# Two spectral convolution layers: the two halves of h are added before the transform over h, for even frequencies

## What was changed

For an even frequency the basis has the same value at h and h + 128, so the two halves of h can be added first. GpSimd does this addition, 2 x 512 elements per partition and step, into two buffers. The even frequencies (column groups 0 and 2) and the sum for frequency 0 then read the folded x; the odd ones (groups 1 and 3) read both halves as before. Each load of x is split into two parts by column. VectorE measures the first two batches before it works on the lists of modes, and GpSimd issues the lists' loads behind its first four additions. The folded buffers lie where z0 was and over constants that are loaded again at the stage's end; fw, the transposed result and the spectrum are reordered to suit.

```diff
 def load(b, wh):
-    for t in range(2):
-        s = 2 * wh + t
-        sp.dma_start(work_mem[:, 4096 * s:4096 * s + 4096], x_p[b, wh, t]).then_inc(x_in[s], 16)
+    for half in range(2):
+        for t in range(2):
+            s = 2 * wh + t
+            sp.dma_start(x_half[:, s, :, half, :],
+                         x_p[b, wh, t].rearrange("p (j h n) -> p j h n", j=2, h=2)[:, :, half, :]
+                         ).then_inc(x_in[2 * s + half], 16)
...
 @block.gpsimd
+    def fold(b, step, first=False):
+        wh, m = step // 4, step % 4
+        bk, before = step % 2, step // 2
+        if m % 2 == 0:
+            for t in range(2):
+                pool.wait_ge(x_in[2 * (2 * wh + t) + m // 2], 16 * (b + 1))
+        if not first or before > 0:
+            pool.wait_ge(z_ready[bk], 4 * b + before)
+        nc.gpsimd.tensor_tensor(folded[bk], x_fold[:, 2 * wh, :, m, :], x_fold[:, 2 * wh + 1, :, m, :],
+                                ALU.add).then_inc(fold_made[bk], 1)
...
 def over_h(b, step):
-    if m == 0:
-        for t in range(2):
-            pe.wait_ge(x_in[2 * wh + t], 16 * (b + 1))
+    pe.wait_ge(fold_made[bk], 4 * b + before + 1)
     if b > 0 or before > 0:
         pe.wait_ge(z_saved[bk], 4 * b + before)
     for t in range(2):
         for j in range(2):
             at = 2048 * j + 512 * m
-            for d in range(2):
-                rows = slice(64 * j + C * d, 64 * j + C * d + C)
-                nc.tensor.matmul(bank(bk)[rows], fh[:, t, d, :], x_flat[:, 2 * wh + t, at:at + 512],
-                                 start=(t == 0), stop=(t == 1))
+            if t == 0:
+                nc.tensor.matmul(bank(bk)[64 * j:64 * j + C], fh[:, 0, :], folded[bk][:, j, :],
+                                 start=True, stop=True)
+            nc.tensor.matmul(bank(bk)[64 * j + C:64 * j + 2 * C], fh[:, 1 + t, :],
+                             x_flat[:, 2 * wh + t, at:at + 512], start=(t == 0), stop=(t == 1))
...
     for d in range(4):
         row = 4 * step + d
-        for t in range(2):
-            for j in range(2):
-                at = 2048 * j + 512 * m + P * d
-                rows = slice(64 * j + C * t, 64 * j + C * t + C)
-                last = nc.tensor.matmul(bank(6)[rows, 0:P], hot[:, C - 1 - row:2 * C - 1 - row],
-                                        x_flat[:, 2 * wh + t, at:at + P],
-                                        start=(row == 0), stop=(row == C - 1))
+        for j in range(2):
+            last = nc.tensor.matmul(bank(6)[64 * j:64 * j + C, 0:P], hot[:, C - 1 - row:2 * C - 1 - row],
+                                    folded[bk][:, j, P * d:P * d + P],
+                                    start=(row == 0), stop=(row == C - 1))
     last.then_inc(z_ready[bk], 1)
...
 @block.vector
+    measure(0)
     dve.wait_ge(modes_in, 48)
     linked(dve, nc.vector.tensor_copy(mode_list, mode_list.bitcast(I32)))
...
-    with dve.Fori(0, pairs) as i:
-        for k in range(2):
-            for wh in range(2):
-                for t in range(2):
-                    dve.wait_ge(x_in[2 * wh + t], 16 * (2 * i + k + 1))
-                for g in range(NG):
-                    last = nc.vector.bn_stats(...)
-                last.then_inc(x_measured[wh], 1)
+    with dve.Fori(1, pairs) as i:
+        measure(i)
```

More of the change, by code:

```diff
@@ L61 @@
 _at = 0
-for _name, _n in (("fh", 2 * 2 * NF), ("hot", 2 * C - 1), ("fw", 2 * SLOT), ("fw0", WR * SLOT), ("turn", P), ("ones", P), ("diag", C), ("gp0", P), ("gpq", P),
-                  ("ident", P), ("fi", W), ("bh", H), ("eps", 1), ("minus", 1), ("even", 1), ("odd", 1)):
+for _name, _n in (("fh", 3 * NF), ("hot", 2 * C - 1), ("fw", 2 * SLOT), ("fw0", WR * SLOT), ("turn", P), ("ones", P),
+                  ("diag", C), ("even", 1), ("odd", 1), ("gp0", P), ("gpq", P), ("fi", W), ("bh", H), ("fold", 384),
+                  ("ident", P), ("eps", 1), ("minus", 1)):
     CONST[_name] = (_at, _n)
@@ L128, in constants @@
     h = p[:, None] + P * np.arange(2)[None]
-    kxs = ([8 * q + g for g in range(NGX) for q in range(NQ)] + [32])[1:]
-    ang = th * ((h[:, :, None] * np.array(kxs)) % H)
-    put("fh", np.stack([np.cos(ang), np.sin(ang)], 2))
+    kxs = np.array([([8 * q + g for g in range(par, NGX, 2) for q in range(NQ)] + [32])[1 - par:17 - par]
+                    for par in range(2)])
+    ang = th * ((h[:, :, None, None] * kxs) % H)
+    trig = np.concatenate([np.cos(ang), np.sin(ang)], 3)
+    put("fh", np.stack([trig[:, 0, 0], trig[:, 0, 1], trig[:, 1, 1]], 1))
     put("hot", np.broadcast_to(np.arange(2 * C - 1) == C - 1, (P, 2 * C - 1)))
@@ L140, in constants @@
     w0 = P * wh + 64 * (p // 64) + 16 * m + WR * d
-    put("fw0", over_ky(w0[:, None] + np.arange(WR)[None]))
+    put("fw0", over_ky(w0[:, None] + np.arange(WR)[None]) * (p % 64 < C)[:, None, None, None])
     turn = np.zeros((2, NY, 2, 2, 2, 2, 16))
@@ L222, in spectral_layers @@
         zt_flat = right_mem[:, 3072:7168].rearrange("p (n c) -> p n c", c=C)
-        z0 = right_mem[:, 7168:7296].rearrange("p (r c) -> p r c", c=C)
+        late, z0_at = CONST["gp0"][0], CONST["ident"][0] - P
+        z0 = ct[:, z0_at:z0_at + P].rearrange("p (r c) -> p r c", c=C)
+        x_fold = work_mem[:, :].rearrange("p (s j m n) -> p s j m n", s=4, j=2, m=4)
+        x_half = work_mem[:, :].rearrange("p (s j h n) -> p s j h n", s=4, j=2, h=2)
+        folded = [m.rearrange("p (j n) -> p j n", j=2) for m in (right_mem[:, 7168:8192], ct[:, late:late + 1024])]
         spread_w = stage_mem[:, :]
@@ L226, in spectral_layers @@
         mode_list, mode_disc = [spec_mem[:, 12288 + 2048 * k:12288 + 2048 * k + 2 * MODES] for k in range(2)]
-        fh = cst("fh").rearrange("p (t d f) -> p t d f", t=2, d=2)
+        fh = cst("fh").rearrange("p (k f) -> p k f", k=3)
         hot = cst("hot")
@@ L296, in spectral_layers @@
         modes_in = sem("modes_in")
-        x_in = [sem(f"x_in{n}") for n in range(4)]
+        late_in = sem("late_in")
+        x_in = [sem(f"x_in{n}") for n in range(8)]
+        fold_made = [sem(f"fold_made{n}") for n in range(2)]
         x_measured = [sem(f"x_measured{n}") for n in range(2)]
@@ L450, in _ @@
             def _(pool):
+                def fold(b, step, first=False):
[8 more added lines that the diff above has]
+                                            ALU.add).then_inc(fold_made[bk], 1)
                 nc.gpsimd.memset(spread_w[64:128, 0:C], 0.0).then_inc(sw_clear, 1)
+                pool.wait_ge(sw_clear, 1)
+                nc.gpsimd.memset(ct[:, z0_at:z0_at + P], 0.0).then_inc(sw_clear, 1)
+                for step in range(4):
+                    fold(0, step, True)
                 n = CONST["fw"][0]
-                pool.wait_ge(x_in[1], 16)
+                pool.dma_start(ct[:, n:late], const[:, n:late]).then_inc(consts_in, 16)
+                n = CONST["ident"][0]
                 pool.dma_start(ct[:, n:], const[:, n:]).then_inc(consts_in, 16)
@@ L457, in _ @@
                 pool.dma_start(mode_disc, disc.rearrange("u n -> (u n)").partition_broadcast(P)).then_inc(modes_in, 16)
+                for step in range(4, 8):
+                    fold(0, step, True)
+                with pool.Fori(1, B) as b:
+                    for step in range(8):
+                        fold(b, step)
+                for bk in range(2):
+                    pool.wait_ge(z_ready[bk], 4 * B)
+                n = CONST["fold"][0]
+                pool.dma_start(ct[:, late:n], const[:, late:n]).then_inc(late_in, 16)
             @block.tensor
@@ L473, in over_h @@
                             at = 2048 * j + 512 * m
-                            for d in range(2):
-                                rows = slice(64 * j + C * d, 64 * j + C * d + C)
-                                nc.tensor.matmul(bank(bk)[rows], fh[:, t, d, :], x_flat[:, 2 * wh + t, at:at + 512],
-                                                 start=(t == 0), stop=(t == 1))
+                            if t == 0:
[3 more added lines that the diff above has]
+                                             x_flat[:, 2 * wh + t, at:at + 512], start=(t == 0), stop=(t == 1))
                     if step == 0 and b > 0:
-                        pe.wait_ge(z0_saved, b)
+                        pe.wait_ge(z0_saved, 2 * b)
                     for d in range(4):
                         row = 4 * step + d
-                        for t in range(2):
-                            for j in range(2):
-                                at = 2048 * j + 512 * m + P * d
-                                rows = slice(64 * j + C * t, 64 * j + C * t + C)
-                                last = nc.tensor.matmul(bank(6)[rows, 0:P], hot[:, C - 1 - row:2 * C - 1 - row],
-                                                        x_flat[:, 2 * wh + t, at:at + P],
-                                                        start=(row == 0), stop=(row == C - 1))
+                        for j in range(2):
```

(43 more changed lines are left out.)

## The computation

```python
def reference(x, L0_w1, L0_w2, L1_w_re, L1_w_im, idx0, idx1):
    x = x + _L0_conv_ref(_gn(x), L0_w1, L0_w2)
    x = x + _L1_conv_ref(_gn(x), L1_w_re, L1_w_im, idx0, idx1)
    return x

def _L0_conv_ref(x, w1, w2):                       # M1 = M2 = 32
    x_ft = jnp.fft.rfftn(x, axes=(1, 2), norm='ortho')
    oc1 = jnp.einsum('bxyi,ioxy->bxyo', x_ft[:, :M1, :M2, :], w1)
    oc2 = jnp.einsum('bxyi,ioxy->bxyo', x_ft[:, -M1:, :M2, :], w2)
    ...                                            # placed in a zero spectrum
    return jnp.fft.irfftn(out_ft, s=spatial, axes=(1, 2), norm='ortho')

def _L1_conv_ref(x, w_re, w_im, idx0, idx1):       # frequencies within radius 16
    x_sel = jnp.fft.rfft2(x, axes=(-3, -2))[:, idx0, idx1, :]
    y_sel = jnp.einsum('bfi,fio->bfo', x_sel, (w_re + 1j * w_im))
    ...
    return jnp.fft.irfft2(y_fft, axes=(-3, -2))
```

## Where the time went without the edit

| | |
|---|---|
| time | 1447.03 us |
| profiled execution | 1454.12 us, its span 1452.3 us |
| TensorE matmul busy | 1337.4 us (92%) |
| VectorE busy | 786.3 us (54%) |
| ScalarE busy | 504.6 us (35%) |
| GpSimd busy | 223.3 us (15%) |
| a load of x in the first stage, 2,048 KB | 11.8 us from issue to landing (median of 64) |

### One profiled run, no edit

How to read it: one execution, slowest core, us unless ns; L and a number is a source line. 1 busy time by engine, 2 the same in 40 slices (tenths; PEclk the granted TensorE clock), 3 DMA queues, 4 the chain that set the end, 5 groups by cost and what they waited for, 6 DMA issues and landing times. The chain is left out here.

```text
span 1452.3 us, 36406 instructions
## 1 busy us (share of the span) xinstructions
PE 1337.4 (92%) x15792; PEld 800.1 (55%) x15792; DVE 786.3 (54%) x1020; ACT 504.6 (35%) x767; POOL 223.3 (15%) x361
## 2 busy tenths in 40 slices
PE   6499999999999996898657999999999999999995
PEld 3255555555555555888656655555555554545542
DVE  1856566655665645666675344554444545554543
ACT  1133333333333335777502332323223242323220
POOL 0000000000000003777712011102021111111000
PEclk9799999999999998999968999999999999999997
DMA  7566656665666562566265399999999999999997
GB/s 281 234 272 278 262 233 257 279 277 234 264 279 270 233 175 45 104 119 114 38 165 163 153 352 414 429 426 428 423 427 423 427 422 424 423 424 422 425 428 307
DMA packets 122380, 426.78 MB, mean 294 GB/s; under 512 B 97248, under 2 KB 97376, under 8 KB 97664
## 3 DMA queue, kind: packets, MB, share of 16 engines
q1 hardware_dynamic: 112672, 288.73, 52.6%
q0 software_dynamic: 9568, 135.88, 22.7%
HBM read 290.36 MB, written 134.22 MB: 292 GB/s over the span
## 5 line engine op out<-in xcount | busy, mean ns | idle before, releaser
L1193 PE MATMUL ps<-work_mem,ct 128*128 128x512 f32 x1024 | 480.9, 609 | 6.7 <-DVE right_mem L1249 3.6
L652 DVE BATCH_NORM_STATS2 right_mem<-work_mem 128x512 f32 x512 | 306.8, 678 | 192.7 <-DMA work_mem<-x 192.3
L1193 PEld LDWEIGHTS ps<-work_mem,ct 128*128 128x128 f32 x1024 | 182.9, 190 | 199.0 <-issue 144.8
L476 PE MATMUL ps<-work_mem,ct 128*32 128x512 f32 x2048 | 250.8, 605 | 32.3 <-issue 18.3
L1249 DVE TENSOR_TENSOR right_mem<-ps,right_mem 128x1024 f32<-128x1024 f32 x128 | 156.0, 1224 | 224.3 <-PE ps L1193 155.5
L1220 ACT COPY work_mem<-ps 128x512 f32<-128x512 f32 x256 | 137.2, 589 | 354.5 <-PE ps L1178 354.5
L1249 DVE TENSOR_TENSOR left_mem<-ps,left_mem 128x1024 f32<-128x1024 f32 x128 | 156.6, 1225 | 111.5 <-PE ps L1193 100.5
L593 ACT COPY left_mem<-ps 128x512 f32<-128x512 f32 x128 | 75.1, 587 | 308.8 <-PE ps L487 308.8
L1178 PEld LDWEIGHTS ps<-ct,work_mem 64*128 64x128 f32 x2048 | 126.7, 191 | 94.8 <-issue 94.8
L487 PEld LDWEIGHTS ps<-work_mem,ct 128*32 128x32 f32 x4096 | 120.7, 111 | 75.3 <-issue 75.3
L1178 PE MATMUL ps<-ct,work_mem 64*128 64x128 f32 x2048 | 150.2, 288 | 3.1 <-PEq L899 2.6
(11 more groups left out here) (114 smaller groups left out, 709.5 us busy)
## 6 DMA issues: line engine op xcount, KB each, us to landing
work_mem<-x SPq DMA_DIRECT2D x64, 2048.0 KB, 11.8
left_mem<-x POOLq DMA_DIRECT2D x32, 2048.0 KB, 14.7
right_mem<-x POOLq DMA_DIRECT2D x32, 2048.0 KB, 14.9
out<-left_mem SPq DMA_DIRECT2D x32, 2048.0 KB, 15.7
out<-right_mem SPq DMA_DIRECT2D x32, 2048.0 KB, 13.5
work_mem<-w SPq DMA_DIRECT2D x64, 256.0 KB, 4.9
work_mem<-v SPq DMA_DIRECT2D x40, 64.0 KB, 2.3
ct<-const POOLq DMA_DIRECT2D x1, 786.0 KB, 12.5
```

The costliest lines, as they stand in the source:

```text
L476: nc.tensor.matmul(bank(bk)[rows], fh[:, t, d, :], x_flat[:, 2 * wh + t, at:at + 512], start=(t == 0), stop=(t == 1))
L652: last = nc.vector.bn_stats(bn[:, 4 * i + 2 * k + wh, 6 * g:6 * g + 6], xr[:, 2 * wh:2 * wh + 2, :, CG * g:CG * g + CG])
L1193: last = nc.tensor.matmul(bank(2 * (e % 2) + d), bh[:, P * t:P * t + P], uu[:, 1024 * j + 512 * d:1024 * j + 512 * d + 512], start=True, s ...
```

## Timing with the edit

Run time went down by 9.6%.

The kernel after takes 1310.72 us (median of 4 runs, 1306.77 to 1313.41) against 1447.68 us before (median of 4 in the same comparison): 137.0 us less, a ratio of 0.9045 with a 95% interval of 0.9011 to 0.9079.

The account below looks back on a forecast made before the run. TensorE was taken to bound the first stage. From 1,447 us, 88 came off for about 6 us over 14 or 15 batches and 10 for the earlier statistics: about 1,348 us, range 1,320 to 1,395.

Parts of the forecast that it names:

- new waiting: First stage, loop of VectorE's statistics and x loads nearly at the new bound: 1 to 2 us a batch allowed.
- the stages behind the first: Stages after the first: the forecast sum has no term for them.
- Main cause: First stage, TensorE's column groups: a quarter of wide matmuls gone, narrow ones halved and run beside the odd frequencies' second half.
- Full or half overlap: First stage, narrow beside odd wide matmuls: full saves 7.8 us a batch (24.8 us), half 3.9 us (28.7 us).
- The forecast's second case: First stage: narrow matmuls wait until the last wide pass is issued and hide about half; 28.7 us a batch, about 1,385.
- Saving per step: First stage, transform over h: a step loses up to 0.98 us if column groups run ahead independently; 7.8 us a batch.
- The loop of load and statistics: First stage: VectorE's 9.6 us per half and a load of about 11 us plus issue, some 22 to 24 us.
- GpSimd's addition: First stage, GpSimd: 1,024 more elements per step, 2.5 us by the nearest row, 20 us a batch, fitting under 24.8.
- The danger named: First stage: GpSimd beside VectorE's statistics needs 4.2 us an addition, 34 us a batch, about 1,468 us; chance of slower 0.05.
- The front: Start of the first stage: VectorE measures ahead of the mode lists, so about 10 us of TensorE's idle time comes back.
- the forecast's full overlap without waits: First stage: narrow matmuls fully hidden beside the odd frequencies and no new waiting; about 1,325 us.

## Looking back

### Why the prediction was wrong

The forecast said faster, to 1,348 us (1,320 to 1,395), because TensorE bounds the first stage and the narrow sums may run beside the odd frequencies' wide matmuls. Direction and mechanism were right; the gain was put some 37 us too small. Two steps failed: the 1 to 2 us of new waiting charged to each batch, over 14 or 15 batches (88 us forecast, 111 measured, 23 us of the miss), and the stages behind the first, put at no change (some 13 us). The second is what took the time below the range.

- **Main cause, right.** The gain is the better filling of TensorE's four column groups: fold the even frequencies, and put the narrow matmuls (128 columns, the sums for frequency 0) in the groups that this frees. The transform over h fell from 2.72 to 1.87 us a step, and TensorE's busy time in the first stage from 510.3 to 399.9 us, 110.5 of the 137.0 us. Both parts are needed: with the narrow sums moved to the odd frequencies' groups, same instructions, the kernel took 1412.9 us, and with the even frequencies unfolded 1419.9, against 1310.7.
- **Full or half overlap: left open, measured full.** The forecast's second case, narrow sums that wait until the last wide pass is issued (28.7 us a batch, 1,385 us), did not happen: they start beside the third of four wide passes, at 148.31 and 148.32 us.
- **Saving per step, slightly too large.** "Up to 0.98 us" was 0.87 (32.60 to 25.64 us a batch, in eight steps; 2.72 to 1.87 us in one step of the traces). The forecast's own numbers give it: two wide passes and eight narrow ones on the even groups (0.87 and 0.98 us) last longer than the four wide ones on the odd groups (1.74), so the even groups are the fullest. A batch is 25.6 us, not 24.8.
- **New waiting, the term that failed most.** The forecast took 1 to 2 us a batch off the saving for waits on x and on VectorE's statistics, and counted 14 or 15 batches: 88 us. From 50 us to the end of the stage TensorE was busy 368.53 of 368.80 us, so there is no such waiting, and all 16 batches lose their 7.0 us: 111 us. The loop of load and statistics, put at 22 to 24 us, did not hold TensorE up at 25.6 us a batch: coming near the bound cost nothing here. VectorE itself waited 2 to 4 us for x at each half, so it had time to spare.
- **GpSimd's addition, right.** The danger named was 4.2 us an addition (a size with no row behind it) beside VectorE's statistics, 34 us a batch. It took 2.39 us, 19.1 us a batch, and the statistics kept their 9.6 us a half. The Trainium skill advises VectorE for an elementwise add, as GpSimd takes about twice as long (GPSIMD Engine Reference, Engine selection). The trace of before agrees in the factor: an elementwise product of that size took VectorE 1.23 us behind the first stage. No run here put the addition on VectorE; GpSimd's time was free, while VectorE had 19.2 of 25.6 us taken.
- **The front, a little too small.** 10 us were forecast for starting the statistics ahead of the mode lists; TensorE's idle time in the first stage fell by 13.4 us, and that order alone, in the kernel before, took 14.8 us off (1432.5 us), its idle time there falling from 32.3 to 17.9 us.
- **A term that was missing.** The stages behind were taken as unchanged. With the 123.9 us of the first stage alone the time would be about 1,324 us, inside the range and near the forecast's full overlap without waits (1,325). The rest comes from the same later code running faster, mostly in the stage that applies the first weights (148.1 to 132.2 us in the traces: 8.7 us less idle time with no visible releaser, and 7.3 us less busy time, at a mean granted clock of 0.99 instead of 0.95). Moving TensorE's instructions by a few dozen matmuls that compute nothing needed took 7.8 us off the kernel before and put 11.4 us on the kernel after, and in both the stage changed accordingly (137.3 and 143.8 us). So the position of the code, which the change altered by removing instructions ahead of it, explains a good part of this share. About 4 us of the 16 are the low clock of the one profile before: with only VectorE's order changed the stage took 143.9 us, at 0.98. How much of the rest is position and how much clock stays open, and that TensorE waits there for instructions is argued, not shown.

### What to carry to other kernels

Where small matmuls run side by side in column groups, count the passes of each group and not the instructions: the fullest group sets the time, and work taken from one group pays only when the work behind it moves into the gap. Before charging for a loop that comes near the new bound but stays under it, ask what it would hold up: here it cost 0.3 us in 369. And before a small gain or loss is put down to a change, look whether stages with the same code have changed too.

### What the runs showed of the hardware

Column groups can run ahead of each other: narrow passes on two groups ran beside the third and fourth wide pass of the other two, and a step's transform took 1.87 us, against 2.72 and 2.73 us when one pair of groups had four wide and eight narrow passes.

The same 4,096 matmuls of 64 columns went from 148.1 to 137.3 us in the kernel before, and from 132.2 to 143.8 us in the kernel after, with 52 or 76 more pairs of weight load and matmul ahead of them in TensorE's stream, run while it waited for its first data. The idle time with no visible releaser in the stage went from 16.1 to 10.6 us and from 7.4 to 15.6 us. The rest of each difference is busy time: 132.1 to 126.7 us (granted clock 0.95 to 0.98) and 124.8 to 128.0 us (0.99 to 0.98).
